# Second normalisation turned by VectorE in squares and placed by DMAs, for six of eight tiles

**Profiler page.** The page is one execution under the profiler, slowest core; times in us unless marked ns, Lnnn a source line. Parts: engine busy times, 40 slices in busy tenths (PEclk is TensorE's granted clock), DMA queues, the critical chain, the costliest instruction groups (busy, mean ns, idle before and its releaser), DMA issues.

```text
span 231.6 us, 4016 instructions
## 1 busy us (share of the span) xinstructions
PE 224.0 (97%) x1450; PEld 197.7 (85%) x1452; DVE 167.5 (72%) x302; ACT 114.0 (49%) x327; POOL 112.8 (49%) x131
## 2 busy tenths in 40 slices
PE   7799799999999999999999999999999999999995
PEld 2566599998878989899988899899988899999994
DVE  2969979999979867798578596798667666592612
ACT  3898775966764637377533237455521312132220
POOL 4687979999787716233740406222720402240240
PEclk9999999999999999999999999999999999999999
DMA  6989994211100103210201013110200022201102
GB/s 190 400 281 263 410 399 80 45 23 25 22 12 11 27 0 113 27 23 0 48 0 23 0 25 113 24 23 4 45 3 11 13 45 93 45 14 34 23 0 91
DMA packets 21331, 17.54 MB, mean 76 GB/s; under 512 B 16320, under 2 KB 17344, under 8 KB 21312
## 3 DMA queue, kind: packets, MB, share of 16 engines
q1 hardware_dynamic: 20880, 17.03, 24.7%
q10 hardware_dynamic: 432, 0.26, 0.5%
HBM read 11.29 MB, written 2.33 MB: 59 GB/s over the span
## 4 chain that ended last, share of the span: by engine, by line
PE 90%; DVE 4%; DMA 2%; ACT 1%; POOL 1%; issue 1%; DVEq 0%
PE ffn L347 12%; PE ffn L348 12%; PE ffn L349 12%; PE HT L347 11%; PE HT L349 11%; PE HT L348 11%; PE in L1333 3%; PE att L1280 3%; PE att L347 3%; PE att L349 3%; PE att L348 3%; PE in L1317 2%; DMA rows<-in_x 2%; PE att L1297 2%; PE att L1293 1%; PE att L1292 1%
## 5 line engine op out<-in xcount | busy, mean ns | idle before, releaser
L510 POOL TENSOR_TENSOR hT_lo<-h,hT_hi 128x512 fp32r<-128x512 f32 x28 | 36.4, 1303 | 60.6 <-ACT hT_hi L716 60.5
L347 PE MATMUL HT<-xfT,w1T_hi 128*128 128x256 f32 x208 | 58.9, 283 | 0.0
L348 PE MATMUL HT<-xfT,w1T_hi 128*128 128x256 f32 x208 | 58.7, 282 | 0.0
L349 PE MATMUL HT<-xfT,w1T_lo 128*128 128x256 f32 x208 | 58.6, 282 | 0.0
L347 PE MATMUL ffn<-w_hi,hT_hi 128*128 128x512 f32 (+1 forms) x112 | 43.0, 384 | 0.0
L348 PE MATMUL ffn<-w_lo,hT_hi 128*128 128x512 f32 (+1 forms) x112 | 42.6, 380 | 0.0
L349 PE MATMUL ffn<-w_hi,hT_lo 128*128 128x512 f32 (+1 forms) x112 | 42.6, 380 | 0.0
L348 PEld LDWEIGHTS HT<-xfT,w1T_hi 128*128 128x128 f32 x208 | 39.1, 188 | 0.4
L347 PEld LDWEIGHTS HT<-xfT,w1T_hi 128*128 128x128 f32 x208 | 39.1, 188 | 0.4
L349 PEld LDWEIGHTS HT<-xfT,w1T_lo 128*128 128x128 f32 x208 | 39.3, 189 | 0.0
L1032 DVE TENSOR_TENSOR_SCAN first<-doubling,in 128x512 bf16<-128x512 bf16 (+1 forms) x32 | 34.7, 1085 | 0.8
(11 more groups left out here) (192 smaller groups left out, 423.5 us busy)
## 6 DMA issues: line engine op xcount, KB each, us to landing
w_raw<-in_w1T SPq DMA_DIRECT2D x7, 512.0 KB, 6.1
w_raw<-in_w SPq DMA_DIRECT2D x7, 512.0 KB, 9.6
out<-rows SPq DMA_DIRECT2D x7, 256.0 KB, 2.0
rows<-in_x SPq DMA_DIRECT2D x1, 1024.0 KB, 13.9
c_rep<-c_rows SPq DMA_DIRECT2D x8, 112.0 KB, 3.5
rows<-in_x SPq DMA_DIRECT2D x2, 256.0 KB, 4.0
rows<-in_x SPq DMA_DIRECT2D x1, 512.0 KB, 8.4
firstT<-first SPq DMA_TRANSPOSE x32, 2.4
```

Source lines behind the costliest of these rows:

```text
L347: nc.tensor.matmul(ps, lhs_hi, rhs_hi, start=start, stop=False)
L348: nc.tensor.matmul(ps, lhs_hi, rhs_lo, start=False, stop=False)
L349: return nc.tensor.matmul(ps, lhs_lo, rhs_hi, start=False, stop=stop)
L510: nc.gpsimd.tensor_tensor(hT_lo[:, m % 2, :], h[:, m % 2, :], hT_hi[:, m % 2, :].bitcast(f32), ALU.subtract).then_inc(hT_lo_ready, 1)
```

**Old kernel.**

| what | value |
|---|---|
| time, median of 3 runs | 233.46 us (233.45 to 234.21) |
| profiled execution: its time, its span | 233.46 us, 231.6 us |
| TensorE (PE) busy | 224.0 us, 97% |
| VectorE (DVE), ScalarE (ACT), GpSimd (POOL) busy | 72%, 49%, 49% |
| the chain that ended last | PE 90%, DVE 4%, DMA 2% |
| granted clock of TensorE | 9 in all 40 slices of the page, mean 1.0 |
| DMA | 17.54 MB, most of it in the first 35 us |

**Reference program.**

```python
# x: (16, 64, 512), ctx: (16, 64, 128), all float32
def xattn(up, ctx):                       # up = layernorm(x)
    q, k, v = Wq @ up, Wk @ ctx, Wv @ ctx  # per batch, 64x64 weights
    att = softmax(q.T @ k / sqrt(64))      # 512 x 128
    return Wskip @ up + v @ att.T
def ffn(xf):                              # xf = layernorm(x), rows of 512
    inter = xf @ c1_w.T @ c2_w.T           # rank 16, 1792 wide
    idx = argmax of each block of 32 in inter    # 56 blocks
    h = relu(w1[idx] . xf)
    return h @ w2t[idx]
x = x + tanh(g_xattn) * xattn(layernorm(x), ctx)
x = x + tanh(g_ffn) * ffn(layernorm(x))
```

**Modification.** For tiles 2 to 7 the four transposes of TensorE (turn_xf) go. Instead VectorE transposes xf in squares of 32 x 32 into the place of the low part of xfT (flip_xf), one DMA writes the result to memory, and four DMAs read it back into xf with the squares in their transposed places; ScalarE and VectorE then take the high and the low part from xf in SBUF instead of from PSUM. The reads wait for the write in the issue order of SyncE, ahead of later turn_first. The wait of energy on xfT_low goes. AV of tile 2 becomes three passes. All engines' orders are changed, in the steady part and in the beginning, where five idle filler products (keep_busy) fewer are issued and attention of tile 2 stands ahead of HT(0, 0).

```diff
+    FLIPPED = 2
+    SQ = 4
+    Q = P // SQ
+    MOVED = 16 * SQ
...
+        xf_rows = nc.dram_tensor("xf_rows", [P, N], f32, kind="Internal").ap()
...
+        def xf_squares(t):
+            return xfT_squares[:, t // 2 % 2, 1, :, t % 2 * P:(t % 2 + 1) * P]
+
+        def raw_xfT():
+            return xf[:].rearrange("p (i d c) -> p d i c", i=SQ, c=Q)
...
+            def xf_out(t):
+                sp.wait_ge(xf_flipped, t - FLIPPED + 1)
+                sp.dma_start(xf_rows.rearrange("p (j w) -> p j w", j=SQ), xf_squares(t)).then_inc(s_xf_out, 16)
+
+            def xf_in(t):
+                sp.wait_ge(s_xf_out, 16 * (t - FLIPPED + 1))
+                for j in range(SQ):
+                    sp.dma_start(xf[j * Q:(j + 1) * Q, :].rearrange("p (i w) -> p i w", i=SQ),
+                                 xf_rows.rearrange("(i c) (j w) -> j c i w", i=SQ, j=SQ)[j]).then_inc(s_xfT, 16)
...
-                for g in range(1, NG):
-                    turn_first(a, g)
-                    turn_first(b, g)
+                turn_first(a, 1)
+                turn_first(b, 1)
+                if p < NP - 1:
+                    xf_out(a + 2)
+                    xf_in(a + 2)
+                turn_first(a, 2)
+                turn_first(b, 2)
+                if p < NP - 1:
+                    xf_out(b + 2)
+                    xf_in(b + 2)
+                turn_first(a, 3)
+                turn_first(b, 3)
...
             def xfT_high(t):
+                if t >= FLIPPED:
+                    act.wait_ge(s_xfT, MOVED * (t - FLIPPED + 1))
+                    nc.scalar.activation(xfT[:, t // 2 % 2, 0, :, t % 2 * P:(t % 2 + 1) * P].rearrange("p d (i c) -> p d i c", c=Q),
+                                         raw_xfT(), ACT.Copy).then_inc(xfT_hi_ready, 1)
+                    return
...
+            def flip_xf(t):
+                dve.wait_ge(xf_ready, t + 1)
+                nc.vector.transpose(xf_squares(t).rearrange("p j (d c) -> p d j c", c=Q), squared(xf[:])
+                                    ).then_inc(xf_flipped, 1)
...
             def xf_step(t):
                 dve.wait_ge(rstd2_ready, t + 1)
-                if t:
+                if t > FLIPPED:
+                    dve.wait_ge(xfT_lo_ready, t)
+                elif t:
                     dve.wait_ge(xf_turned, t)
...
                 cs = slice(t % 2 * P, (t % 2 + 1) * P)
+                if t >= FLIPPED:
+                    parts = xfT[:, t // 2 % 2, :, :, cs].rearrange("p a d (i c) -> p a d i c", c=Q)
+                    nc.vector.tensor_tensor(parts[:, 1, :, :, :], raw_xfT(), parts[:, 0, :, :, :].bitcast(f32), ALU.subtract
+                                            ).then_inc(xfT_lo_ready, 1)
+                    return
...
                 ps = AV_ps(t)
-                if t == 1:
+                if t <= 2:
...
-                if t > 2:
-
-                    pe.wait_ge(xfT_lo_ready, t)
```

TensorE's order in the beginning and in the loop over the pairs:

```diff
             keep_busy(4)
             energy(1)
-            keep_busy(5)
             turn_probs(0, 0)
+            keep_busy(4)
             turn_probs(0, 1)
+            xattn(0)
+            turn_probs(1, 0)
             keep_busy(4)
-            turn_probs(1, 0)
-            xattn(0)
             turn_probs(1, 1)
+            AV(2)
             xattn(1)
-            AV(2)
             turn_xf(0)
+            energy(2)
             keep_busy(4)
             keep_busy(4)
-            keep_busy(4)
+            low_rank(0)
             turn_xf(1)
-            energy(2)
-            low_rank(0)
+            turn_probs(2, 0)
+            inter(0, 0)
+            turn_probs(2, 1)
             low_rank(1)
+            xattn(2)
             HT(0, 0)
...
                 if p < NP - 1:
                     xattn(a)
+                HT(p, 3)
+                inter(2 * p, 2)
+                if p < NP - 1:
+                    AV(b)
                 down(p, 0)
-                if p < NP - 1:
-                    AV(b)
-                HT(p, 3)
-                if p < NP - 1:
-                    turn_xf(a)
-                inter(2 * p, 2)
                 inter(2 * p + 1, 2)
+                if p < NP - 1:
+                    energy(b)
                 down(p, 1)
-                if p < NP - 1:
-                    energy(b)
                 HT(p, 4)
-                HT(p, 5)
-                if p < NP - 1:
-                    low_rank(a)
+                if p < NP - 1:
                     turn_probs(b, 0)
                     turn_probs(b, 1)
+                HT(p, 5)
+                if p < NP - 1:
+                    xattn(b)
+                    low_rank(a)
                 down(p, 2)
-                if p < NP - 1:
-                    xattn(b)
                 inter(2 * p, 3)
+                down(p, 3)
                 inter(2 * p + 1, 3)
                 HT(p, 6)
+                down(p, 4)
                 if a + 2 < TILES:
                     AV(a + 2)
-                down(p, 3)
-                if p < NP - 1:
-                    turn_xf(b)
+                if p < NP - 1:
                     inter(a, 0)
-                down(p, 4)
-                if p < NP - 1:
                     low_rank(b)
-                down(p, 5)
+                    HT(p + 1, 0)
                 if a + 2 < TILES:
                     energy(a + 2)
                 if p < NP - 1:
                     inter(b, 0)
-                    HT(p + 1, 0)
+                down(p, 5)
                 down(p, 6)
```

More of the change, by code:

```diff
@@ L141, in flamingo_gated_layer @@
         xf = sb("xf", [P, N])
-        xfT = sb("xfT", [P, 2, 2, ND, W], f32r)
+        xfT, xfT_flat = sb_under("xf_turned_squares", "xfT", [P, 4 * ND, W])
+        xfT_squares = xfT_flat[:].rearrange("p (g a d w) -> p g a d w", g=2, a=2, d=ND)
+        xfT = xfT[:].rearrange("p (g a d) w -> p g a d w", g=2, a=2)
         t_parts = sb("t_parts", [P, 4, P], f32r)
@@ L156, in flamingo_gated_layer @@
         last_banks = [ffn_ps[1], att_ps[0]]
+        PT_squares = PT_flat[:, PAIR * N:2 * PAIR * N]
         other = xfT[:, 1, :, :, :].rearrange("p a d w -> p (a d w)")
@@ L202, in PT_lo, with raw_PT, squared @@
             return flat_p.rearrange("p (s b n) -> p s b n", s=2, b=PAIR)
+        def raw_PT(t, half):
+            return probs_std[:].rearrange("p (i k c) -> p i k c", i=SQ, c=Q)[:, :, half * ND:(half + 1) * ND, :].rearrange(
+                "p i k c -> p k i c")
+        def squared(ap):
+            return ap.rearrange("p (k i c) -> p k i c", i=SQ, c=Q)
+        def xf_squares(t):
+            return xfT_squares[:, t // 2 % 2, 1, :, t % 2 * P:(t % 2 + 1) * P]
+        def raw_xfT():
+            return xf[:].rearrange("p (i d c) -> p d i c", i=SQ, c=Q)
         def e_ps(t, half):
@@ L293, in flamingo_gated_layer @@
         probs_turned = sem("probs_turned")
+        s_xf_out = sem("xf_rows_written")
+        xf_flipped = sem("xf_flipped")
+        s_xfT = sem("xfT_in_place")
         PT_hi_ready = sem("PT_hi_ready")
@@ L522, in _ @@
             identity()
+            zero_t()
             x_rstd_step(0)
@@ L530, in _ @@
             normalise(0, 1)
+            w1_low(0)
+            w1_low(1)
             normalise(1, 0)
-            w1_high(2)
-            w1_low(0)
             normalise(1, 1)
-            c1_low()
             ctx_low(2)
@@ L538, in _ @@
             rstd2_step(0)
+            c1_low()
             up_low(2)
+            w1_high(2)
+            ctx_low(3)
+            w1_high(3)
             rstd2_step(1)
-            w1_low(1)
-            zero_t()
-            w1_high(3)
             w1_low(2)
+            normalise(2, 0)
+            normalise(2, 1)
             w1_low(3)
             w1_low(4)
+            w1_low(5)
             mean1(3)
-            normalise(2, 0)
-            w1_low(5)
+            w1_low(6)
+            rstd1_step(3)
             w2_low(0)
[L551 to L554, removed]
             w2_low(1)
             w2_low(2)
+            rstd2_step(2)
+            up_low(3)
+            w1_low(7)
+            mean1(4)
             w2_low(3)
-            w2_low(4)
+            normalise(3, 0)
+            normalise(3, 1)
+            ctx_low(4)
             hT_low(0, 0)
             hT_low(0, 1)
-            rstd2_step(2)
-            ctx_low(3)
+            w2_low(4)
+            rstd1_step(4)
             w2_low(5)
-            up_low(3)
             w2_low(6)
             w2_low(7)
+            hT_low(0, 2)
+            rstd2_step(3)
+            hT_low(0, 3)
+            hT_low(0, 4)
+            up_low(4)
             w2_low(8)
[L568 to L571, removed]
             w2_low(9)
-            normalise(3, 1)
+            hT_low(0, 5)
             w2_low(10)
             w2_low(11)
[L576 to L581, removed]
             w2_low(12)
@@ L588, in _ @@
                 if p < NP - 1:
+                    mean1(b)
                     normalise(a, 0)
@@ L592, in _ @@
                 if p < NP - 1:
+                    rstd1_step(b)
                     ctx_low(b)
```

(284 more changed lines are left out.)

29 lines of the change are left out of this document (10 added, 19 removed).

**Outcome.** The kernel now needs 0.68% less time.

The changed kernel takes 232.50 us (median of 20 runs, 231.87 to 233.26), the kernel before 234.08 us beside it (20 runs, 233.10 to 234.91). The ratio is 0.9932, 95% interval 0.992 to 0.9945: 0.7% faster, 1.6 us. The profiled execution took 232.42 us with a span of 230.6 us; that of before was one of its quicker ones (233.46 us, span 231.6 us), so the two spans differ by 1.0 us only.

What follows compares the result with a forecast made beforehand. The prediction took TensorE, without gaps from 30 us, to bound the kernel: 233.46 us less 2.6 for six turns, the beginning counted as nearly neutral, rounded to 231.0 us, range 229.0 to 234.0.

Steps and rivals of the forecast that it cites:

- TensorE has no gap, so the turns are worth 0.44 us each: From 30 us on TensorE has no gap; removing six turn_xf of 0.44 us each is worth 2.6 us.
- The trip fits: Between xattn(b) and low_rank(b): path of 10 to 11.5 us beside about 13 us of TensorE work, 1.5 to 3 us spare.
- The beginning is nearly neutral: Beginning: fewer fillers save about 1 us at most, HT starts about 3 us later; could move 1.5 us either way.
- The strongest way to the other side: Three pairs: round trip 8 us or more, not 5; TensorE waits 1 to 2 us each: about 235 us; slower 0.16.

**Why the prediction was right about the direction and the steady part, and 1.5 us too low.**

**Main cause, as measured.** The change takes 24 transposes, six groups of 0.44 us, off a TensorE that has no gap behind the first 35 us; that is worth 2.6 us. Its new orders of the beginning give about 1 us of this back. What is left is 1.6 us (234.08 to 232.50 us). The forecast of 231.0 us is 1.5 us below the measured time for two reasons: about 1.0 us is the beginning, and 0.6 us is that the sum started from 233.46 us, the median of three runs of the kernel before, while 20 runs have 234.08 us (rounding the sum up took 0.1 us off).

**"TensorE has no gap, so the turns are worth 0.44 us each": right.** From xattn of tile 4 to the last product the kernel went from 133.16 to 131.43 us, 1.73 us for four turns. With six such groups added to the changed kernel it took 234.99 us, 2.5 us more. With three quarters of the transposes left out of the kernel before, and nothing else changed, the time fell by 2.5 us (2.0 expected, interval 1.8 to 3.3), and in its trace by 1.31 us behind xattn of tile 4, three quarters of four turns.

**"The trip fits": right, but with less to spare than forecast.** Forecast were 10 to 11.5 us from the end of xattn to the turned parts against some 13 us of TensorE's work. Tile 5, the second of its pair, in the changed kernel, from the timelines of VectorE, SyncE, ScalarE, VectorE and TensorE:

```profile
120.03 0.71 DVE L1026 STREAM_TRANSPOSE xf_turned_squares<-xf 128x512 f32<-128x512 f32 x1
...
120.78 0.53 SPq L437 DMA_DIRECT2D xf_rows<-xf_turned_squares  x1
123.36 1.74 SPq L442 DMA_DIRECT2D xf<-xf_rows  x4
...
126.68 0.63 ACT L742 ACTIVATE xfT<-xf 128x512 fp32r<-128x512 f32 x1 [0.64 <-DMA xf<-xf_rows]
...
127.34 0.69 DVE L1060 TENSOR_TENSOR xfT<-xf,xfT 128x512 fp32r<-128x512 f32 x1 [0.69 <-ACT xfT L742]
...
128.97 0.64 PE L1383 MATMUL in<-xfT,c1T_parts 128*128 128x256 f32 x4
```

The flip took 0.71 us, from its end to the start of xfT_high there are 5.9 us (write, four issues of 0.43 us each, last landing), and from the end of xattn (116.31) to the end of xfT_low (128.03) 11.7 us. low_rank came 0.94 us after that, not 1.5 to 3; for the last tile it was 0.46 us. Most of what I had too low is the trip: 5.9 us against 4.5 to 5.5. The four reads are issued one after the other, which takes 1.74 us, and I had left that out. With the old beginning and the changed loop together the last trip was late once, by 0.3 us. The Trainium skill, page "DMA: Bandwidth & Descriptors", section "Latency and other measured facts", puts the fixed cost of a DMA at about 2 us, most of it the receipt from the target memory; the 2.0 us of a 64 KB read here agree.

**"The beginning is nearly neutral": this step failed.** It was given 1.5 us either way and put at zero: HT was to start about 3 us later with about 3 us more done. In the two profiled executions it cost 1.6 us: xattn of tile 4 is 0.73 us later with 0.88 us less to do. On the medians it cost about 1.0 us (2.6 expected less 1.6 measured). The changed beginning combined with the old loop took 233.97 us, not measurably below the kernel before (ratio 0.9985, 0.9963 to 1.0007), although it is two turns shorter. The forecast compared TensorE's idle time and fillers with those saved. In the profiled executions HT(0, 0) started 4.35 us later (34.68 against 30.33 us) with only about 3.2 us more done, so about 1.2 of the 1.6 us are lost ahead of it, where the short pieces of tile 2's softmax now stand; the other 0.5 us lie between it and xattn of tile 4, and of them only one wait of 0.16 us (for t_low, at 70.4 us) was found. The chain that ended last in the changed kernel, ahead of HT(0, 0):

```profile
26.52 0.61 DVE neg_max L1015
...
27.15 1.24 ACT probs L731 x7
...
28.44 1.62 ACT probs L731 x9
...
30.34 1.05 POOL probs L524
...
31.44 0.65 PE att L1346 x4
32.09 0.52 PE in L1383 x4
```

From 26.5 to 31.4 us the chain runs over VectorE, ScalarE and GpSimd, while TensorE does fillers and waits 0.56 us for the probabilities; in the kernel before TensorE runs without a gap from 27.45 us on, in the changed one from 31.44. Two smaller things were added: AV of tile 2 is six products of about 0.11 us instead of four with the same columns, 0.7 us instead of 0.4, and TensorE waits more often (5.6 us in the whole execution against 4.6). Behind the two of these waits that were read in the timeline (at 17.03 and 25.12 us) the second product comes 0.11 and 0.07 us later than in dense flow. Which piece of the order costs how much was not settled. With the old beginning ahead of the changed loop the kernel took 233.70 us where 232.3 was expected. Its trace shows 0.65 us of gaps at the seam of the two orders and 0.6 us lost behind them, so that kernel does not confirm the 1.0 us. The one move tried, HT(0, 0) ahead of the second half of that softmax, made the kernel 2.9 us slower (235.36 us), since VectorE and ScalarE stood still for 3.7 and 3.9 us behind it. So inside these orders the early softmax is needed by the fixed queues of the other engines.

**Why the cost depends on what it is compared with.** The old beginning has ScalarE wait for the load of w2 ahead of the first turned tile: 1.51 us in the profiled execution of the kernel before, 2.37 us in that with the old beginning and the changed loop, where the first low_rank waited 0.44 us, and 2.98 us in that with three quarters of the six tiles' transposes left out, where it waited 1.03 us and HT(0, 0) started 1.74 us later than before. Kernels with the old beginning spread over 1.8 to 2.5 us (233.10 to 234.91, 232.83 to 235.30, 231.25 to 233.21 us), those with the new one over 0.5 to 1.4 us (231.87 to 233.26, 233.55 to 234.32, 234.71 to 235.23, 234.76 to 236.03 us). The changed order takes that wait away; its beginning costs 1.6 us against the profiled execution of before, in which the wait was short, and 1.0 us on the medians. That this wait makes the spread is likely: 1.74 us is also about the distance of the two clusters of times of that last kernel (231.3 and 232.7 to 233.2 us). It is not shown, since each kernel has one trace only.

**"The strongest way to the other side" did not happen, but for a reason.** It was a trip of 8 us or more with TensorE waiting 1 to 2 us per pair. The trip takes 5.9 us and does no harm because of the new orders, in which VectorE has other work ahead of xfT_low: with the same mechanism for four tiles in the old orders the kernel took 254.14 us, VectorE stood still up to 5.0 us at xfT_low, and TensorE waited 14.7 us in the loop.

**What to carry to other kernels.**

Work taken off an engine without gaps is worth its full time, but count the beginning as a chain of its own, by walking the short pieces over all engines up to the first dense stretch; idle sums don't show it. A round trip through memory of 6 us is free only where the in-order engine that consumes it has that much other work placed ahead of the consumer; check the last repetition, which has the least. Keep waits for bulk loads behind the pieces that the start of the dense work hangs on, and take the profile of a kernel with a spread for one draw from it.

**What the runs showed of the hardware that was not expected.**

The kernel with the mechanism of the change in the old orders (254.14 us) lost more than TensorE's waits. Its granted clock falls behind the long ones; from its stretches (length, PE busy, granted clock, DMA share, GB/s), and TensorE's timeline:

```profile
108.00:112.00 4.00, 1.33 (x9) 0.93 0.03 8
112.00:116.00 4.00, 4.00 (x25) 0.65 0.16 33
116.00:120.00 4.00, 4.00 (x34) 1.00 0.18 37
...
110.67 0.38 PE L374 MATMUL HT<-xfT,w1T_hi 128*128 128x256 f32 x1 [2.98 <-DVE h L1110]
...
112.17 0.41 PE L374 MATMUL HT<-xfT,w1T_hi 128*128 128x256 f32 x1
112.38 0.41 PE L375 MATMUL HT<-xfT,w1T_hi 128*128 128x256 f32 x1
```

After an idle time of 2.98 us TensorE worked on at the full rate (0.12 us from one product of 256 columns to the next, 2.4 GHz), then from 111.5 to 114.7 us at half of it (0.21 us, 1.2 GHz). The same came behind the two other long waits of its loop: the granted clock was 0.61 from 172 to 176 us, behind 4.29 us of idle time, and 0.57 from 200 to 204 us, behind 3.58 and 0.92 us. Behind 1.98 and 0.91 us it stayed at 1.00 (135 to 143 us). A long wait is not the only thing ahead of a fall: in the same execution the granted clock was 0.50 from 10 to 12 us too, behind waits of 0.88 and 0.31 us, behind which the profiled executions of the kernel before and of the changed one kept 1.00. The Trainium skill, page "TensorE: Matmul & The Clock Gate", section "Wait — 56ns, not 53.3ns?", gives columns divided by 1.2 GHz from start to start when the array is throttled; 256 columns would be 213 ns, and the trace agrees with 0.21 us. A wait of 3 us therefore costs more than itself, by about 15 slow products of 0.09 us each here, 1.4 us. In the changed kernel TensorE has no wait over 0.9 us behind its first product, and the clock is 1.00 in every stretch.
